# A two-layer mixer and expert network in two halves: first-layer weights split once and stored, the second half's patch stage beside the first mixer, wider side slots, down and combine steps further behind

## The edit

- `conv` is parted into `patch` and `mixer`, each with its own slot and rate. The patch stage of half B runs beside the mixer of half A ahead of the dense work (slots -96 to -1), with buffers and PSUM banks of its own.
- The first layer's 24 weight blocks are split once, for half A, and stored; half B loads the split blocks (1 MB each) from DRAM into the ring. There are 48 splits, not 72; the ring has three places, and the second layer's pieces go through it too.
- In the mixer the scan's steps lie three slots apart, not two; the sum over states of step j is issued after the scan of step j + 1.
- The normalisation rows of the next expert are asked for by ScalarE, earlier, and scaled earlier.
- In the routed stage the down product is that of tile i - 2, not i - 1; the combine step of half A starts at slot 12, not 4, and its TensorE transposes stand six slots behind theirs of before. The first gathers and the first routed expert's weights no longer wait for the last first-layer matmul.

```diff
+FIRST = -96
+PACE = 1.15
+LATE = 1.15
+RING = 3
+HB = E0 * PE0
-def split_schedule():
-    for n in range(2 * E0):
-        for i in range(PE1):
-            at = n * USES + 8 * i
-            order.append((at - 5, n * PE0 + 2 * i, None))
-            order.append((at - 1, n * PE0 + 2 * i + 1, None))
-            order.append((at + 1, None, n * PE1 + i))
+def ring_schedule():
+    blocks = [(4 * q - 7, q, None) for q in range(2 * HB)]
+    pieces = [(-38 + 5 * i, None, i) for i in range(6)]
+    pieces += [(16 * i + 2, None, 6 + i) for i in range(6)]
+    pieces += [(FFN + 6 * i + 2, None, 12 + i) for i in range(12)]
+    for slot, q, n in sorted(blocks + pieces, key=lambda part: part[0]):
+        if len(order) >= RING:
+            before = order[-RING]
+            free = before[0] + 5 if before[1] is None else 4 * before[1] + 4
+            slot = max(slot, free)
+        order.append((slot, q, n))
...
+            def blocks_again():                       # ScalarE's queue
+                for q in range(HB, 2 * HB):
+                    i, first = place_of[q], place_of[q - HB]
+                    yield places[i][0]
+                    place_free(act, i)
+                    act.wait_ge(ring_stored[first % RING], stores(first))
+                    act.dma_start(ring[:, i % RING, :, :].bitcast(f32), w0_dram[q - HB])\
+                        .then_inc(w0_loaded[i % RING], 16)
...
-            Beside(conv(0, 0, 0)).finish()
-            mix = [Beside(conv(0, 1, 0)), Beside(conv(1, 0, FFN + 1))]
-            for s in range(2 * FFN):
+            beside = [Beside(part) for part in (
+                patch(0, 0, FIRST), mixer(0, 0, FIRST + 29, 1), patch(0, 1, FIRST + 27, 0.7), mixer(0, 1, 0, PACE),
+                patch(1, 0, FFN, 0.8), mixer(1, 0, FFN + 23, 1))]
+            for s in range(FIRST, 2 * FFN):
...
                 for j in range(JC):
-                    yield at + 42 + 2 * j
+                    yield step(17 + 3 * j)
...
                     v.tensor_tensor_scan(flat(s), flat(s), flat(db[:, :, :]), 0.0, ALU.mult, ALU.add)\
                         .then_inc(scanned, 1)
+                    if j:
+                        yield step(18 + 3 * j)
+                        total(j - 1)
+                    yield step(19 + 3 * j)
                     v.wait_ge(scanned, c * JC + j + 1)
-                    link(v.tensor_tensor(s, s, Bb[:, NS:, :], ALU.mult))
-                    v.tensor_reduce(yy[:, j, :], s.rearrange("p n t -> p t n"), AX.X, ALU.add).then_inc(yr_ready, 1)
+                    v.tensor_tensor(s, s, Bb[:, NS:, :], ALU.mult).then_inc(weighted, 1)
...
                 if i == 0:
-                    pool.wait_ge(used, 2 * FFN)
+                    pool.wait_ge(rm_free, 2 * E0 * FC)
+                    pool.wait_ge(xn_ready, 2 * E0 * FC)
...
             def combine(h, at):                       # TensorE's queue
                 for t in range(TL):
-                    yield at + 4 * t + 2
+                    yield at + 4 * t + 8
...
-            mix = [Beside(conv(1, 1, SIDE)), Beside(combine(0, SIDE))]
+            mix = [[Beside(part) for part in (patch(1, 1, SIDE), mixer(1, 1, SIDE + 29, LATE))], [Beside(combine(0, 3 * SIDE))]]
...
-                if i:
-                    down_rows(i - 1, slot_of(i - 1)[1])
+                if i >= 2:
+                    down_rows(i - 2, slot_of(i - 2)[1])
```

More of the change, by code:

```diff
@@ L313, in y_stores, with stores, loads, place_free @@
             return 16 * (((h + 1) * NM - r + 1) // 2)
+        def stores(i):
+            return 16 * sum(1 for _, _, _, k in splits if k % RING == i % RING and k <= i)
+        def loads(i):
+            return 16 * sum(1 for k in range(i % RING, i + 1, RING) if places[k][1] is not None and places[k][1] >= HB)
+        def place_free(eng, i):
+            if i >= RING:
+                _, q, n = places[i - RING]
+                if q is not None:
+                    eng.wait_ge(used, block_used(q))
+                if q is None or q < HB:
+                    eng.wait_ge(ring_stored[i % RING], stores(i - RING))
+        def patch_buffers(c):
+            if c == 1:
+                return 0, 2, 3, xtok_b, RI_b, ptok_b
+            return 4, 6, 7, xtok, RI, ptok
         block = ctx.enter_context(nc.Block())
@@ L380, in second_layer, with load_expert, first_expert @@
                 sp.dma_start(rw, router).then_inc(rw_loaded, 16)
+            def load_expert(h, e):
+                for q in range(PE1):
+                    sp.dma_start(w1[:, e % 2, q, :].bitcast(f32),
+                                 w1_dram[e * PE1 + q].rearrange("p a n -> p (a n)")).then_inc(w1_loaded, 16)
+                sp.wait_ge(w1_loaded, 16 * PE1 * (h * E1 + e + 1))
+                sp.sem_inc(w1_ready, 1)
+            def first_expert():
+                yield 2 * FFN - 7
+                sp.wait_ge(lo_done, len(splits))
+                sp.wait_ge(used, 2 * FFN - (USES - 2 * PAIRS))
+                for i in range(len(places) - RING, len(places)):
+                    sp.wait_ge(ring_stored[i % RING], stores(i))
+                for q in range(PE1):
+                    sp.dma_start(w1[:, 0, q, :].bitcast(f32), w1_dram[q].rearrange("p a n -> p (a n)"))\
+                        .then_inc(w1_loaded, 16)
             load_images(0)
@@ L390, in _ @@
             load_raw(1)
[L392 to L396, removed]
+            beside = [Beside(part) for part in (raw_pieces(), second_layer(), first_expert())]
+            for s in range(FIRST, 2 * FFN):
+                for part in beside:
+                    part.upto(s)
+            sp.wait_ge(w1_loaded, 16 * PE1)
+            sp.sem_inc(w1_ready, 1)
             sp.wait_ge(used, 2 * FFN)
-            sp.wait_ge(w1_stored, 16 * NP1)
             for h in range(2):
@@ L467, in low_parts @@
             def low_parts():
-                for r, (slot, q, n) in enumerate(splits):
+                for r, (slot, q, n, i) in enumerate(splits):
                     yield slot
                     pool.wait_ge(hi_done, r + 1)
-                    to = stage if q is None else ring[:, q % 2, :, :]
+                    to = ring[:, i % RING, :, :]
                     pool.tensor_tensor(to[:, 1, :], raw[:, r % 2, :], to[:, 0, :].bitcast(f32), ALU.subtract)\
@@ L495, in put @@
                                         ysb[:, r, :], None).then_inc(y_stored[r], 16)
-            low, mix = Beside(low_parts()), Beside(conv(0, 0, 0))
-            mix.finish()
-            low.upto(-1)
-            mix = [Beside(conv(0, 1, 0)), Beside(conv(1, 0, FFN + 1))]
-            for s in range(2 * FFN):
[L502 to L506, removed]
+            beside = [Beside(part) for part in (
+                low_parts(), patch(0, 0, FIRST), mixer(0, 0, FIRST + 29, 1), patch(0, 1, FIRST + 27, 0.7), mixer(0, 1, 0, PACE),
+                patch(1, 0, FFN, 0.8), mixer(1, 0, FFN + 23, 1))]
+            for s in range(FIRST, 2 * FFN):
+                for part in beside:
+                    part.upto(s)
+            for part in beside:
+                part.finish()
+            beside = [Beside(part) for part in (patch(1, 1, SIDE), mixer(1, 1, SIDE + 29, LATE))]
             for i in range(XSR):
@@ L510, in _ @@
             for i in range(2 * NM):
[L511 to L514, removed]
+                for part in beside:
+                    part.upto(3 * i + 2)
+                    if i == NM - 3:
+                        part.finish()
                 stop = NM if i < NM - 3 else min(NM + 2 * (i - NM + 4), 2 * NM)
@@ L573, in conv @@
                 for part in range(2):
-                    yield at + 30 + part
+                    yield step(6 + part)
                     if part == 0:
@@ L668, in weight, with block_ready @@
                 at = (2 * k + u) * P
-                return ring[:, q % 2, 0, at:at + P], ring[:, q % 2, 1, at:at + P]
+                place = place_of[q] % RING
+                return ring[:, place, 0, at:at + P], ring[:, place, 1, at:at + P]
+            def block_ready(q):
+                if q < HB:
+                    pe.wait_ge(lo_done, split_of[q] + 1)
+                else:
+                    pe.wait_ge(w0_loaded[place_of[q] % RING], loads(place_of[q]))
             def gate_up(n, m, c, u):
@@ L701, in _ @@
             pe.wait_ge(consts, 16 + 32 * PG)
-            Beside(conv(0, 0, 0)).finish()
-            mix = [Beside(conv(0, 1, 0)), Beside(conv(1, 0, FFN + 1))]
-            for s in range(2 * FFN):
+            beside = [Beside(part) for part in (
+                patch(0, 0, FIRST), mixer(0, 0, FIRST + 29, 1), patch(0, 1, FIRST + 27, 0.7), mixer(0, 1, 0, PACE),
+                patch(1, 0, FFN, 0.8), mixer(1, 0, FFN + 23, 1))]
+            for s in range(FIRST, 2 * FFN):
                 n, i = s // USES, s % USES
-                if i < 2 * PAIRS:
+                if 0 <= s and i < 2 * PAIRS:
                     gate_up(n, i // (2 * FC), i // 2 % FC, i % 2)
-                else:
```

(41 more changed lines are left out.)

436 lines of the change are left out of this document (242 added, 194 removed).

## What the kernel has to compute

```python
# x: (16, 512, 24, 12). Two layers; each is x += mixer(x), then x += ffn(x)
def mixer(x, ...):
    p   = x.reshape(B, C, 3, H//3, 3, W//3).mean(axis=(3, 5))     # 9 patches an image
    tok = p.reshape(B, C, 9).transpose(0, 2, 1) @ pe_W + pe_b
    xc, z = split(layernorm(tok) @ in_W)
    u   = silu(conv1d(xc, conv_w) + conv_b)
    dlt, Bp, Cp = split(u @ xproj_W);  delta = softplus(dlt @ dt_W + dt_b)
    state += delta_l * (A * state + B_l * u_l)                    # scan over 9 steps, 384 x 16 states
    y_l = (state * C_l).sum(-1)
    out_tok = ((y + u * D) * silu(z)) @ out_W
    return bilinear(out_tok as 3 x 3, to 24 x 12)
# layer 0: 4 experts, token t goes to expert t % 4:
gate, up = split(x4 @ gate_up[e]);  out = (silu(gate) * up) @ down[e]        # 512 -> 2*512 -> 512
# layer 1: a router picks the best 2 of 8 experts for each token:
gate, up = split(t @ gate_up[e]);   out += score * (silu(gate) * up) @ down[e]  # 512 -> 2*256 -> 512
```

## Baseline

| | |
|---|---|
| median of 3 runs | 1376.64 us (1374.26 to 1381.2) |
| the profiled execution | 1379.38 us, span 1377.6 us |
| mean granted TensorE clock | 0.876 of full speed |
| TensorE matmul busy | 1071.1 us (78%) |
| VectorE busy | 755.8 us (55%) |
| ScalarE busy | 491.5 us (36%) |
| GpSimd busy | 441.9 us (32%) |
| DMA moved | 224.43 MB, mean 163 GB/s |

### One profiled run, no edit

One profiled execution on the slowest core, in us unless ns is written; L12 is line 12 of the kernel. 1 busy time (PEld: TensorE's weight loads), 2 busy tenths in 40 slices (PEclk: granted clock), 3 DMA queues, 4 the chain that ended last, 5 costly groups with the idle time before them and its releaser, 6 DMA issues. The chain is left out here.

```text
span 1377.6 us, 17796 instructions
## 1 busy us (share of the span) xinstructions
PE 1071.1 (78%) x5842; PEld 893.4 (65%) x5842; DVE 755.8 (55%) x1350; ACT 491.5 (36%) x993; POOL 441.9 (32%) x308
## 2 busy tenths in 40 slices
PE   7434798658979996588767995997599688889964
PEld 4323778648878786478766674786478566667853
DVE  5376674677756747777673445753543233333325
ACT  3320432523234335234603436255223233333332
POOL 1112234343345344444313334333124222223310
PEclk9656899879989998798878998999799899999985
DMA  9300443623447444245416454445444667666439
GB/s 296 123 0 10 128 145 109 196 76 117 133 139 216 116 152 137 78 136 179 169 61 255 153 199 179 162 145 198 155 142 138 227 245 264 246 220 231 184 131 327
DMA packets 111202, 224.43 MB, mean 163 GB/s; under 512 B 9940, under 2 KB 71860, under 8 KB 101388
## 3 DMA queue, kind: packets, MB, share of 16 engines
q1 hardware_dynamic: 76824, 139.57, 30.9%
q0 software_dynamic: 13760, 45.10, 9.5%
q10 hardware_dynamic: 20532, 38.61, 8.0%
HBM read 156.60 MB, written 66.66 MB: 162 GB/s over the span
## 5 line engine op out<-in xcount | busy, mean ns | idle before, releaser
L527 PE MATMUL ps<-sb_xnH,sb_ring 128*128 128x288 f32 x512 | 169.5, 331 | 26.4 <-DVE sb_xnL L1371 16.9
L494 POOL DMA_INDIRECT y_dram<-sb_ysb,sb_target x86 | 85.4, 993 | 323.6 <-ACT sb_ysb L1001 319.9
L472 POOL TENSOR_TENSOR sb_ring<-sb_raw,sb_ring 128x1024 fp32r<-128x1024 f32 x48 | 120.0, 2501 | 210.1 <-ACT sb_ring L930 210.1
L1424 DVE TENSOR_TENSOR sb_xtL<-ps,sb_xtH 128x512 fp32r<-128x512 f32 x86 | 59.4, 691 | 179.6 <-ACT sb_xtH L981 171.0
L737 PE MATMUL ps<-sb_w,sb_xtH 128*128 x344 | 154.8, 450 | 1.8 <-DVE sb_hh L1431 0.7
L528 PE MATMUL ps<-sb_xnH,sb_ring 128*128 128x288 f32 x512 | 154.7, 302 | 0.0
L529 PE MATMUL ps<-sb_xnL,sb_ring 128*128 128x288 f32 x512 | 154.2, 301 | 0.0
L739 PE MATMUL ps<-sb_w,sb_xtH 128*128 x344 | 138.9, 404 | 0.0
L738 PE MATMUL ps<-sb_w,sb_xtL 128*128 x344 | 138.3, 402 | 0.0
L527 PE MATMUL ps<-sb_itH,sb_ring 128*128 128x288 f32 x256 | 95.5, 373 | 38.5 <-DVE sb_X L1389 20.1
L527 PEld LDWEIGHTS ps<-sb_xnH,sb_ring 128*128 128x128 f32 x512 | 100.5, 196 | 35.4 <-issue 30.6
(11 more groups left out here) (207 smaller groups left out, 2445.8 us busy)
## 6 DMA issues: line engine op xcount, KB each, us to landing
sb_w<-w_dram SPq DMA_DIRECT2D x48, 1024.0 KB
sb_raw<-in_w_ffn SPq DMA_DIRECT2D x96, 256.0 KB, 5.2
w_dram<-sb_stage SPq DMA_DIRECT2D x24, 1024.0 KB, 5.0
sb_raw<-in_w_ffn SPq DMA_DIRECT2D x24, 512.0 KB, 3.7
sb_X<-in_x SPq DMA_DIRECT2D x16, 576.0 KB, 8.8
xn_dram<-sb_XN ACTq DMA_DIRECT2D x18, 512.0 KB, 3.1
sb_g<-y_dram ACTq DMA_DIRECT2D x18, 512.0 KB
out_x<-sb_X ACTq DMA_DIRECT2D x16, 576.0 KB
```

The source lines that it names most:

```text
L472: pool.tensor_tensor(to[:, 1, :], raw[:, r % 2, :], to[:, 0, :].bitcast(f32), ALU.subtract)\
L494: pool.indirect_dma_start(y_dram[h], bass.IndirectOffsetOnAxis(ap=target[:, h, m:m + 1], axis=0), ysb[:, r, :], None).then_inc(y_stored[r] ...
L527: pe.matmul(out_ap, w[0], xh, start=start, stop=False)
L1424: v.tensor_tensor(xtL[:, i % 2, :, :], PS[:, 0, :].rearrange("p (k n) -> p k n", n=P), xtH[:, i % 2, :, :].bitcast(f32), ALU.subtract).the ...
```

## Forecast, written ahead of the run

TensorE was busy 1071.1 of the 1377.6 us span, so only some 306 us of idle time could be won. Gains of 12 + 35 + 45 = 92 us gave 1285 us, range 1230 to 1345.

## Measured

The edit saved 6.6% of the run time.

The changed kernel takes 1286.84 us (median of four runs, 1281.59 to 1287.85), the kernel before on the same chip 1375.45 us: a ratio of 0.9345, 95% interval [0.9302, 0.9388]. The profiled execution has a span of 1286.0 us against 1377.6 us.

A forecast was written before the change was run, and what follows sets the result against it.

The forecast's parts named there:

- three places: Ahead of the dense work, first layer's experts, routed experts: TensorE's gaps there filled or removed, worth 12, 35 and 45 us.
- TensorE's work stays as it is, only gaps can be won: Whole kernel: matmuls stay as they are, busy 1071.1 us; only some 306 us of TensorE idle time can be filled or removed.
- The patch stage, 20 us off the dense stage, 8 us onto the first stretch, net 12: Ahead of the dense work: half B's patch stage moves there, 20 us leave the dense stage, prologue grows 8 us.
- 35 us more in the dense stage, from calmer VectorE queues, wider steps and 24 spared splits: First layer's experts: TensorE's waits of 29.6 and 18.4 us by VectorE's held queue ease; 35 us won.
- 45 us in the routed stage: Routed experts: more down product distance, later combine step and earlier gather take two thirds of TensorE's waits, 45 us.
- three waits: Routed experts: TensorE waits 32.7 us for the low part, 29.3 us for the combine step, 10.8 us for the first gather.
- The last combine step stays: End of the kernel: the last combine step, alone there, stays; no gain claimed.
- The way to the other side, ScalarE's queue held by 1 MB loads: ScalarE's queue: 48 in-order stops and a stretched prologue turn the first two gains to losses, near 1390 us; slower 0.08.

The follow-up runs named there:

- run 7: Changed kernel with the combine step's order of before and side work ahead of the hidden parts, start at slot 7 (the 7 is this slot), down product at i - 2: 1307.98 us.

## Afterwards

### Why the prediction was right

The forecast was 1285 us, from three places worth 12, 35 and 45 us; 1286.84 us was measured. The main cause of the measured outcome is in two parts. On half B of the routed stage the transposes of the combine step no longer stand right behind the VectorE step that feeds them: that stretch fell from 274 to 237 us. With the combine step put back there, and the order of side work within a tile with it, TensorE waited 29.3 us for the weighted rows again, the stretch took 272 us and the kernel 1308.0 us; with only the order of side work put back the stretch took 235 us, so the 35 us are the combine step's. Its later start (slot 12, in that run 7) was not told apart from its distance. Ahead of the dense stage the second half's patch stage fills TensorE's gaps: with it put back the kernel took 1307.2 us. These two are 35 and 20 of the 89 us. Another 22.6 us, all in the dense stage, have no cause shown.

- *TensorE's work stays as it is, only gaps can be won: wrong in its second half.* The 5842 matmuls are the same, but their busy time fell from 1071.1 to 1044.4 us, 27 of the 92 us of span. The mean granted clock rose from 0.876 to 0.903 of the higher level, 2.4 GHz. The forecast had no such term.
- *The patch stage, 20 us off the dense stage, 8 us onto the first stretch, net 12: right in kind, both terms too small.* With the patch stage put back, half A of the dense stage took 34.6 us more, 31.9 us of it busy time, and the first stretch 13.6 us less. The net was about 20 us. The 20 us for its TensorE work were too small from the start: in the kernel before, the patch stage of half A holds TensorE from 10.15 to 36.72 us without a gap, 26.6 us. The first and the last of these rows:

```profile
10.15 6.23 PE L547 MATMUL ps<-sb_mats,sb_X 128*128 128x128 f32 x28 [10.15 <-DMA sb_X<-in_x]
...
30.55 6.17 PE L554 MATMUL ps<-sb_xtok,sb_RI 128*72 128x512 f32 x14
```

- *35 us more in the dense stage, from calmer VectorE queues, wider steps and 24 spared splits: too large, and its causes mostly did not bear it.* The stage won 59.0 us; less the patch stage's 34.6 us that leaves 24.4 us. Splitting everything twice again cost about 5 us of the stage, and the narrow scan steps with late normalisation cost nothing (1284.2 us). With the patch stage, the splits and the narrow steps put back at once, the dense stage was still 22.6 us shorter than before. What carries these is open. The edits common to all runs are the ring of three places with its earlier slots, the bias step moved to ScalarE, and the patch and normalisation details; none was tried alone. One difference that they share shows in the trace: VectorE's subtraction that ends the normalisation lasts 2121 ns in the kernel before and 1347 to 1355 ns in the changed kernel and in that with all three put back, with the same shape, 15 times in the stage, 11.5 us in all. What it is worth in time was not measured.
- *45 us in the routed stage: right in size (46.8 us), wrong in its division.* The forecast took some two thirds of three waits, 72.8 us together. The combine step's wait gave 35 us, more than its 29.3 us: of the 34 us between the half B with the routed stage's order of before in full (271 us) and that of the changed kernel (237 us), 21.6 us are idle time and 12.5 us busy time (235.77 against 223.32 us), with a granted clock under 0.9 in ten of 67 windows of 4 us against three of 59. The down product's 32.7 us gave nothing in this kernel: with it at tile i - 1 again the wait came back as 31.5 us and the kernel took 1285.0 us, because 35.6 us of waits for the hidden rows, the next weights and the result's copy shrank to 7.5 us. The first gather's wait went from 10.8 to 8.2 us only.
- *Why the down product's distance gave nothing.* The same diff moved the side work on VectorE and ScalarE behind part of the next step within a tile. In routed half A, where no combine step runs, the two edits can be told apart. With the side work in its old place, half A took 320 us with the near down product and 302 us with the far one; with the side work in its new place it took 319 and 318 us. So the distance is worth 18 us, and the new place of the side work takes them away: with only that put back the kernel took 1268.8 us. How the order slows half A was not traced to a single wait; the waits for the hidden rows fell from 16.1 to 12.5 us and those for the result's copy from 7.5 to 5.7 us, a part of the 16 us.
- *The last combine step stays: right*, 47.6 and 46.0 us.
- *The way to the other side, ScalarE's queue held by 1 MB loads: it did not happen.* The source has 24 such loads, not 48. TensorE waited 5.3 us in all for a block from DRAM, and ScalarE's busy time fell by 17 us.

The sum came out so close because errors cancelled: 12 against about 19 us, 35 against 24 us, 45 against 47 us. That part is luck. Where the gain would lie (the gaps ahead of the dense stage, the waits in the routed stage) was foreseen; what each edit is worth was not.

### What to carry to other kernels

A step that one engine feeds to another in the same slot stalls the second engine each time; put the consumer some slots behind the producer, and price that by the stage's length and not by the wait alone (29 us of wait, 35 us of time here). A wait that vanishes from the list is won only if the stage got shorter: look for what has taken its place, and for a buffer that now comes free later. When one diff moves several distances, undo them singly and together, and compare by stage: the run with the down product put back had an unchanged total (1285.0 us) and the run with the combine step put back was plainly slower (1308.0 us), and each had a stretch that was faster, by 7 and by 18 us. The order of side work inside a tile alone was worth 18 us.

### What the runs showed of the hardware

- The patch stage of half B (112 matmul records) added 21.9 us to TensorE's busy time in the gappy first stretch (88.86 less 66.99 us) and 31.9 us among dense matmuls (223.44 less 191.49 us). These are differences of totals: its own matmuls last as long in both places, the pooling products 597 and 595 ns on average and the transposes 292 and 299 ns. What stood beside them changed: in the first stretch the granted clock rose from 0.70 to 0.77 with them, and the dense matmuls ran at 0.91 with them and at 0.93 without.
- Removing 67.7 us of GpSimd subtraction and 24 ScalarE copies from the dense stage moved it by 5 us only: 205.9 and 138.1 us of GpSimd busy time in 518.2 and 512.8 us. An additional 37.7 MB of DMA traffic over the whole kernel showed as 5.3 us of waits.
- With TensorE busy for 225.56 of 230 us (the down product put back, routed half B) the granted clock was 1.00, the 2.4 GHz level; with 241.21 of 274 us in the same stretch before it was 0.94. After one of the combine step's waits, of 1.6 us, with the routed stage's order of before put back, it was 0.52 for a stretch of 3.2 us.
